# Latent evictions moved from ScalarE to VectorE, and a deferred copy in the normalization stage

### What does this kernel compute?

```python
xn = _layernorm(x, axis=-1)
qkv = xn @ c_attn_w.T + c_attn_b                 # 16 heads of 64
q_lat = q @ q2l_w.T + q2l_b                      # 64 -> 32 per head
k_lat = k @ kv2l_w.T + kv2l_b
v_lat = v @ kv2l_w.T + kv2l_b
q_lat = q_lat * cos + _rotate_half(q_lat) * sin
k_lat = k_lat * cos + _rotate_half(k_lat) * sin
q_for_k = q_lat @ wqk_w.T + wqk_b
att = softmax(causal(einsum('bhql,bhkl->bhqk', q_for_k, k_lat) * L ** (-0.5)))
y = einsum('bhqk,bhkl->bhql', att, v_lat) @ l2o_w.T + l2o_b
s = y @ cproj_w.T + cproj_b
g = _silu(ffn(xn))                               # int weights, silu(gate) * up, hidden 3072
return x + s * g
```

### What was edited?

In the first stage the copy of a tile's transposes out of PSUM is put in a list and emitted at the top of the next tile, behind that tile's load. In the preparation the two evictions with bias, of q and of k, are done by VectorE with `tensor_scalar` and no longer by ScalarE with `activation`. That of v stays on ScalarE.

```diff
--- before.py
+++ after.py
@@ -427,6 +427,7 @@
         rxnT = res("xnT")
         epscol = st_f[:, 159:160]
         E("vector", lambda e: e.memset(epscol, EPS), writes=[res("eps")], inc="dv")
+        p0ev = []
         E("vector", lambda e: e.memset(ones64_b[64:65, 0:256], 0.0),
           writes=[res("ones64")], inc="dv")
         E("vector", lambda e: e.memset(ones64_b[64:65, 0:64], 1.0),
@@ -444,6 +445,8 @@
             rst = res("st%d" % tt)
             E("sync", lambda e, d=wfp, s=dram["x"][tt * 128:(tt + 1) * 128, :]:
               e.dma_start(out=d, in_=s), writes=[rwf], inc="dL", amt=16)
+            if p0ev:
+                p0ev.pop(0)()
             E("vector", lambda e, s=wfp, st=st: e.reduce_sum(st[:, 0:1], s, axis=AX.X),
               reads=[rwf], writes=[rst], inc="dv")
             E("scalar", lambda e, s=wfp, st=st, jk_b=jk_b: e.activation(
@@ -473,9 +476,13 @@
                     ident_b[:]),
                   reads=[rxn, res("ident_b")], writes=[rPT], inc="pe")
             xr = xnT[:].rearrange("p (c t) -> p c t", c=NCT)[:, :, tt * 128:(tt + 1) * 128]
-            E("scalar", lambda e, xr=xr: e.copy(xr, PT[:, 0:1024].rearrange(
-                "p (c t) -> p c t", c=NCT)),
-              reads=[rPT], writes=[rxnT, res("xnT%d" % (tt // 4))], inc="sc")
+            def ev(xr=xr, tt=tt):
+                E("scalar", lambda e, xr=xr: e.copy(xr, PT[:, 0:1024].rearrange(
+                    "p (c t) -> p c t", c=NCT)),
+                  reads=[rPT], writes=[rxnT, res("xnT%d" % (tt // 4))], inc="sc")
+            p0ev.append(ev)
+        while p0ev:
+            p0ev.pop(0)()
         if "xnT" in dbg:
             E("gpsimd", lambda e: e.dma_start(out=dbg["xnT"], in_=xnT[:]),
               reads=[rxnT], inc="dG", amt=16)
@@ -558,9 +565,9 @@
                     VL[0:64, :], wlat_v_b[:], qkvt[p]["v"][:, sl], start=True,
                     stop=True, skip_group_check=True),
                   reads=[res("wlat_v_b"), rv], writes=[rVL], inc="pe")
-                E("scalar", lambda e, lq=lq, QL=QL: e.activation(
-                    lq[:, 0:512], QL[:], AF.Identity, bias=blat_f[:, 0:1]),
-                  reads=[rQL, res("blat")], writes=[rlq], inc="sc")
+                E("vector", lambda e, lq=lq, QL=QL: e.tensor_scalar(
+                    lq[:, 0:512], QL[:], blat_f[:, 0:1], None, ALU.add),
+                  reads=[rQL, res("blat")], writes=[rlq], inc="dv")
                 E("vector", lambda e, sl=sl, lq=lq: e.tensor_mul(
                     rtmp0[0:64, :], lq[0:64, 0:512], cos_f[:, sl]),
                   reads=[rlq, res("cos")], writes=[rt0], inc="dv")
@@ -570,9 +577,9 @@
                 E("vector", lambda e, rp_=rp_: e.tensor_add(
                     rp_[:, 0:512], rtmp0[0:64, :], rtmp1[0:64, :]),
                   reads=[rt0, rt1], writes=[rrp], inc="dv")
-                E("scalar", lambda e, lk=lk, KL=KL: e.activation(
-                    lk[:, 0:512], KL[:], AF.Identity, bias=blat_f[:, 1:2]),
-                  reads=[rKL, res("blat")], writes=[rlk], inc="sc")
+                E("vector", lambda e, lk=lk, KL=KL: e.tensor_scalar(
+                    lk[:, 0:512], KL[:], blat_f[:, 1:2], None, ALU.add),
+                  reads=[rKL, res("blat")], writes=[rlk], inc="dv")
                 E("vector", lambda e, sl=sl, lk=lk: e.tensor_mul(
                     rtmp0[0:64, :], lk[0:64, 0:512], cos_f[:, sl]),
                   reads=[rlk, res("cos")], writes=[rt0], inc="dv")
```

### What does the profiler show before the change?

One profiled execution on the slowest core, in us unless ns is written; L12 is line 12 of the kernel. 1 busy time (PEld: TensorE's weight loads), 2 busy tenths in 40 slices (PEclk: granted clock), 3 DMA queues, 4 the chain that ended last, 5 costly groups with the idle time before them and its releaser, 6 DMA issues.

```text
span 1766.4 us, 17964 instructions; the slowest of 8 cores (1732.9 to 1766.4 us)
## 1 busy us (share of the span) xinstructions
PE 1397.9 (79%) x5152; PEld 508.4 (29%) x5152; DVE 606.6 (34%) x1177; ACT 645.7 (37%) x1170; POOL 0.2 (0%) x4
## 2 busy tenths in 40 slices
PE   0135588688688688687597598989999999999998
PEld 0112222222222222222222122234444444434443
DVE  3436632532632632632623623221222222212222
ACT  2432263263353363363362465624333333311110
POOL 0000000000000000000000000000000000000000
PEclk9998855755755755756756755579999999988889
DMA  3220000000000000000000000012222222135443
GB/s 101 86 72 35 25 1 12 24 1 13 24 1 13 24 1 12 24 1 12 24 1 13 24 1 1 1 48 74 82 72 83 73 73 83 60 131 164 122 132 119
DMA packets 19074, 82.26 MB, mean 47 GB/s; under 512 B 2914, under 2 KB 3492, under 8 KB 15780
## 3 DMA queue, kind: packets, MB, share of 16 engines
q1 hardware_dynamic: 18980, 81.11, 14.2%
HBM read 72.72 MB, written 8.39 MB: 46 GB/s over the span
## 4 chain that ended last, share of the span: by engine, by line
PE 71%; DVE 19%; issue 5%; ACT 3%; DMA 1%; DVEq 1%; SPq 0%; ACTq 0%
PE SA L859 9%; PE PG L690 7%; PE PD L696 6%; PE SA L664 6%; PE PA L518 6%; PE SA L922 6%; PE PB L518 5%; PE PB L859 5%; PE PA L859 5%; PE SA L745 3%; PE PA L922 3%; PE PB L922 3%; PE SA L749 3%; PE PA L802 2%; PE PB L802 2%
## 5 line engine op out<-in xcount | busy, mean ns | idle before, releaser
L675 ACT ACTIVATE arena<-SA 128x512 bf16<-128x512 f32 (+1 forms) x320 | 170.7, 533 | 260.6 <-DVE arena L761 108.2
L690 PE MATMUL PG<-arena 128*64 128x512 bf16 (+1 forms) x320 | 180.7, 565 | 76.8 <-DVE arena L685 50.9
L664 PE MATMUL SA<-arena 32*128 32x512 bf16 (+1 forms) x320 | 167.1, 525 | 59.4 <-ACT arena L585 40.8
L696 PE MATMUL PD<-arena 128*64 128x512 bf16 (+1 forms) x320 | 177.5, 564 | 4.1 <-DVE arena L738 4.1
L859 PE MATMUL SA<-xnT,wbuf_b 128*128 128x512 bf16 x768 | 173.6, 379 | 0.0
L518 PE MATMUL PA<-xnT,arena 128*128 128x512 bf16 x384 | 103.6, 418 | 55.6 <-DVE arena L511 55.6
L682 DVE TENSOR_TENSOR arena<-arena,mask_b 128x128 bf16<-128x128 bf16 x128 | 28.5, 223 | 289.2 <-ACT arena L675 286.0
L664 PEld LDWEIGHTS SA<-arena 32*128 32x128 bf16 x320 | 31.4, 98 | 268.8 <-issue 268.7
L859 PEld LDWEIGHTS SA<-xnT,wbuf_b 128*128 128x128 bf16 x768 | 75.1, 98 | 90.6
L561 ACT ACTIVATE arena<-PA,blat_f 128x512 f32<-128x512 f32 x16 | 11.0, 687 | 244.1 <-PE PA L549 243.9
L471 PE MATMUL PT<-ident_b,rtmp 128*128 128x128 bf16 x128 | 16.2, 307 | 104.6 <-DVE rtmp L467 104.6
(11 more groups left out here) (126 smaller groups left out, 1697.5 us busy)
## 6 DMA issues: line engine op xcount, KB each, us to landing
arena<-wqkv SPq DMA_DIRECT2D x24, 512.0 KB, 4.4
wbuf_i<-wg SPq DMA_DIRECT2D x24, 512.0 KB, 3.9
arena<-wu SPq DMA_DIRECT2D x24, 512.0 KB, 3.9
arena<-wd SPq DMA_DIRECT2D x8, 1536.0 KB, 13.6
arena<-x SPq DMA_DIRECT2D x16, 512.0 KB, 4.1
xnT<-xT SPq DMA_DIRECT2D x8, 1024.0 KB, 10.0
out<-xnT SPq DMA_DIRECT2D x8, 1024.0 KB, 5.5
arena<-wcproj SPq DMA_DIRECT2D x8, 512.0 KB, 4.0
```

The costliest lines, as they stand in the source:

```text
L664: E("tensor", lambda e, i=i, qoff=qoff, N=N, p=p, SAp=SAp: e.matmul(SAp[:, 0:N], aug_k[p][0:32, i * 128:(i + 1) * 128], aug_q[p][0:32, qof ...
L675: E("scalar", lambda e, N=N, ip=ip, SAp=SAp: e.activation(pt_A[ip][:, 0:N], SAp[:, 0:N], AF.Exp, scale=SCL), reads=[rSAp], writes=[rpa], i ...
L690: E("tensor", lambda e: e.matmul(PG[0:64, qoff - 512 * j:qoff - 512 * j + N], aug_v[p][:, i * 128:i * 128 + 64], pt_A[ip][:, 0:N], start=( ...
L696: E("tensor", lambda e: e.matmul(PD[0:64, qoff - 512 * j:qoff - 512 * j + N], aug_v[p][:, i * 128 + 64:(i + 1) * 128], pt_B[ip][:, 0:N], s ...
```

### How long did it take before?

| what | value |
| --- | --- |
| median time of 2 runs | 1770.84 us (1766.35 to 1775.33) |
| the profiled execution's own time | 1767.96 us |
| its span, slowest core (3) | 1766.4 us |
| spans of the 8 cores | 1732.9 to 1766.4 us |
| mean granted TensorE clock, by core | 0.765 to 0.780 |
| TensorE busy (PE) | 1397.9 us, 79% |
| VectorE busy (DVE) | 606.6 us, 34% |
| ScalarE busy (ACT) | 645.7 us, 37% |
| chain that ended last | PE 71%, DVE 19%, issue 5%, ACT 3% |

### What did the forecast say?

VectorE's in-order queue was taken to bound each group's preparation: 8 groups x 6.0 us = 48 us on 1771 gives 1819 us, taken as 1817 for overlap, with the first-stage copy at 0; range 1800 to 1829 us.

### What happened to the run time?

Slower: a run takes 2.4% more time than it did.

| | before | after |
| --- | --- | --- |
| median time | 1766.3 us (10 runs) | 1817.99 us (12 runs) |
| ratio of the compared runs | | 1.0235, 95% interval 1.014 to 1.0331 |
| spans in the profile, cores at full clock in the last stage | 1732.9 to 1743.8 us (6 cores, mean 1737.0) | 1783.9 and 1787.8 us (2 cores, mean 1785.9) |
| spans of the other cores | 1764.6 and 1766.4 us | 1813.7 to 1816.7 us (6 cores) |
| DVE busy, ACT busy | 606.6, 645.7 us | 648.9, 605.1 us |

The account below looks back on a forecast made before the run.

Parts of the forecast that it names:

- The deferred copy changes nothing.: First stage: each copy popped at the top of the next tile leaves every engine's order as it was, 0 us.
- VectorE's chain ahead of the masks is what TensorE waits for, and ScalarE's relief is worth nothing.: Each group's preparation: TensorE idles 7.14 us for a mask behind VectorE's rotary chain; ScalarE's 44 us of relief limits nothing.
- The wait would be found before the value matmul.: End of each preparation: TensorE idles 7.14 us before the first value matmul; the added evictions delay the masks it needs.
- The term of 6.0 us per group (eight evictions at 0.75 us).: Each group's preparation: eight evictions of 751 ns in VectorE's queue add about 6.0 us, 48 us over eight groups.
- Nothing but the chain changes.: Preparations: nothing else waits there, so the evictions' 48 us adds in full to 1771 us.
- The longer rest of TensorE could win clock back.: Ones matmuls: a better granted clock wins 2.5 us per group, about 1799 us; chance of ending within 2% 0.16.
- about 2 for overlap: At the borders: some overlap lowers the forecast from 1819 to 1817 us.

### Why was the prediction right in its cause, and how its sum came out?

The main cause of the loss: the eight evictions per group went into VectorE's in-order queue, which was already the limit of the preparation. The time from a group's first latent matmul to its first value matmul went from 19.8 to 25.0 us in each of the seven groups with an attention behind them, and group 0 took 5.3 us more: 41.4 us of the 48.9 us that like cores lost. Moving the q eviction alone cost just half of that per group (22.4 us). Leaving the evictions on ScalarE and doing eight VectorE multiplies twice instead cost the same kind of time (26.1 us, and 1819.37 us for the kernel). Taking the evictions out altogether, with the multiplies reading PSUM, gave 20.5 us, and the kernel lost 11.3 us on like cores in place of 48.9.

- *The deferred copy changes nothing.* Right. It is emitted in the same place of every engine's order; alone, with the evictions put back on ScalarE, the ratio was 1.0004 (0.9939 to 1.007), and like cores differed by 1.1 us.
- *VectorE's chain ahead of the masks is what TensorE waits for, and ScalarE's relief is worth nothing.* Right. ScalarE was busy 40.6 us less (645.7 to 605.1), and nothing became faster.
- *The wait would be found before the value matmul.* This was the picture of the forecast, and the trace differs: that wait fell from 7.14 to 4.70 us, and 6.32 us appeared before a score matmul that needs the bank of the q latents. Read alone, that line (44.2 us in all) would blame the PSUM bank. The kernel without these evictions keeps 33.0 us of that wait and loses only 7.1 us in its preparations, and the one that repeats eight multiplies loses 51.0 us there while ScalarE frees the banks. So it is the same delay seen at an earlier instruction.
- *The term of 6.0 us per group (eight evictions at 0.75 us).* Mis-sized: it measured 5.2, so 41.4 us in place of 48. An eviction adds 0.66 us to a chunk (5.25 us with one, 4.59 with none), not its 0.75. The trace after shows why: eviction to dependent multiply 0.85 us, but the add that used to be followed by a dependent multiply after 0.79 us is now followed by an independent eviction after about 0.61 (152.10 to 152.71 us in group 0). That is 0.85 + 0.61 - 0.79 = 0.67. The independent eviction starts before the 0.68 us of the add are over. Against this, the first eviction now also stands behind VectorE's last eviction of the q, k, v projections: latent matmul to first multiply was 1.27 us (325.13 to 326.40) and is 1.86 (332.63 to 334.49). 0.59 + 7 x 0.66 = 5.2.
- *Nothing but the chain changes.* Incomplete. The profiles show 5.6 us more in the seven attentions (527.7 to 533.3 us, mean of the cores). There the granted clock is mostly 0.50, with single short stretches at full clock, whose number changes by core and run. One ones matmul pair took 1.05 us before and 2.00 us at the same place after. But the kernel with only the deferred copy, whose order is that of before, had 529.7 us with cores from 522.3 to 538.1, and the one with multiplies twice 527.6. So these 5.6 us may be scatter in part or in whole; no run isolates them.
- *The longer rest of TensorE could win clock back.* It did not: no run with a longer preparation had a shorter mean attention than 527.6 us beside 527.7.

That 1817 us met 1817.99 so closely is luck; the cause and the size within some us are not. The forecast was 1770.84 + 48, less about 2 for overlap. Measured were 1766.3 + 41.4 in the preparations + 7.5 outside them (48.9 - 41.4) + 2.8 by which the medians rose more than like cores (51.7 - 48.9). So a start 4.5 us too high and a main term 6.6 us too large, of which about 2 were taken off by guess, stood against some 10 us that had no term.

### What carries over to other kernels?

An engine's share of busy time over the whole kernel (VectorE 34%, ScalarE 37%) does not say where work may be moved; ask which engine's queue the next waiting instruction stands behind in that stage. A wait on a freed bank can be the early sight of a delay that comes anyway: before blaming it, see whether the time falls when only the chain gets shorter and the wait stays. And where an eviction only serves a multiply, adding the bias in the multiply itself takes it out of both queues at 0.05 to 0.07 us per operation. On VectorE that was far cheaper than the eviction, but here, where ScalarE had room, it was no gain over before (11.3 us lost on like cores).

### What did the runs show of the hardware that was not expected?

The granted clock in the last stage is not the same on all cores. The windows of two cores before, and two after, in the w_down stage (us, busy and instruction count of PE, PEld, DVE, ACT, POOL; granted clock, DMA share, GB/s):

```profile
core 3: us, PE busy (x) PEld busy (x) DVE busy (x) ACT busy (x) POOL busy (x), PEclk, DMA share, GB/s
1580.00:1730.00 150.00, 150.00 (x573) 62.13 (x572) 37.26 (x55) 14.93 (x25) 0.00 (x0) 0.81 0.45 137
...
core 5: us, PE busy (x) PEld busy (x) DVE busy (x) ACT busy (x) POOL busy (x), PEclk, DMA share, GB/s
1580.00:1730.00 150.00, 146.03 (x677) 65.99 (x675) 45.77 (x70) 18.51 (x31) 0.00 (x0) 1.00 0.41 154
```

```profile
core 0: us, PE busy (x) PEld busy (x) DVE busy (x) ACT busy (x) POOL busy (x), PEclk, DMA share, GB/s
1630.00:1780.00 150.00, 150.00 (x697) 67.99 (x696) 44.65 (x68) 17.91 (x30) 0.00 (x0) 1.00 0.43 151
...
core 6: us, PE busy (x) PEld busy (x) DVE busy (x) ACT busy (x) POOL busy (x), PEclk, DMA share, GB/s
1630.00:1780.00 150.00, 150.00 (x573) 62.34 (x572) 37.25 (x55) 14.93 (x25) 0.00 (x0) 0.81 0.47 135
```

It is 0.81 on cores 2 and 3 before and on cores 2 to 7 after, and 1.00 on the rest; the same 150 us hold 573 matmuls or up to 697. Such cores end about 28 to 29 us later (1765.5 against 1737.0 before, 1815.1 against 1785.9 after). By their spans, four other runs of before and two of after had no such core: the means over their cores are 1736.9 and 1786.6 us, 49.7 apart, which bears out the loss on like cores. As the metric is the slowest core, one such pair sets the time, and the number of runs with none decides a small comparison: that is why moving the q eviction alone cost 25.9 us on like cores and only 9 us in the median. What picks the cores was not tried. The Trainium skill, page "TensorE: Matmul & The Clock Gate", section "Seeing it yourself", tells of a peak-current limiter that takes a whole die to 13/16 of the clock soon after a third core on it starts dense matmuls. The share agrees (0.81). The rest does not agree here: before, cores 0 and 1 stayed at 1.00 beside cores 2 and 3 of the same die, and on core 3 the matmuls ran densely for 360 us at 1.00 (columns as above):

```profile
1190.00:1550.00 360.00, 360.00 (x1669) 163.19 (x1668) 75.39 (x146) 127.86 (x210) 0.00 (x0) 1.00 0.23 75
```

The clock fell to 0.81 only at about 1570 us, some 7 us after TensorE had begun again behind a rest of 4.33 us (1563.40 us). On the other nine cores that fell in these profiles it came at the same place, a few us into the last stage.

A VectorE operation of 64x512 f32 that reads PSUM and adds the bias took 0.74 to 0.755 us where the plain multiply from SBUF took 0.684 to 0.688. The Trainium skill, page "VectorE: DVE Perf Modes", section "Rules for kernel authors", says to accept the slower PSUM source or to copy first if many operations follow. Here two operations follow each latent; skipping the copy cost 0.7 us of preparation time per group, and doing the copy on VectorE cost 5.2. The copy on ScalarE, as before, was the cheapest of the three.
